# Expert pairs and feed-forward tiles in one loop, with row normalising and rounding on ScalarE

**Trace summary.** The page is one execution under the profiler, slowest core; times in us unless marked ns, Lnnn a source line. Parts: engine busy times, 40 slices in busy tenths (PEclk is TensorE's granted clock), DMA queues, the critical chain, the costliest instruction groups (busy, mean ns, idle before and its releaser), DMA issues.

```text
span 1087.1 us, 18880 instructions
## 1 busy us (share of the span) xinstructions
PE 935.1 (86%) x6538; PEld 519.7 (48%) x6538; DVE 743.1 (68%) x1637; ACT 546.5 (50%) x1517; POOL 206.0 (19%) x337
## 2 busy tenths in 40 slices
PE   0687889889999998999999999998942899569996
PEld 0344546545656564565665655664411344224442
DVE  4248896666877575778576767784421399889894
ACT  2557766766675674676667676753110221123330
POOL 1212211102221223132222121211320021101111
PEclk9989999999999998999999999999966899969999
DMA  9315645355576353555434444479349852216564
GB/s 265 84 39 117 146 108 120 96 145 127 150 171 165 108 120 86 135 124 116 113 91 117 105 108 106 105 156 189 107 120 214 165 112 49 49 24 146 131 126 97
DMA packets 305662, 131.85 MB, mean 121 GB/s; under 512 B 275232, under 2 KB 279840, under 8 KB 305568
## 3 DMA queue, kind: packets, MB, share of 16 engines
q1 hardware_dynamic: 301728, 118.03, 48.7%
q0 software_dynamic: 3840, 12.60, 3.4%
HBM read 42.76 MB, written 20.99 MB: 59 GB/s over the span
## 4 chain that ended last, share of the span: by engine, by line
PE 60%; DVE 17%; SPq 7%; ACT 6%; issue 5%; DMA 3%; POOL 2%; DVEq 1%; ACTq 0%; POOLq 0%
PE S L236 5%; PE S L238 5%; PE S L237 5%; PE QB L236 5%; PE QB L237 4%; PE QB L238 4%; PE S L644 4%; PE OUTB L236 4%; PE OUTB L237 4%; PE OUTB L238 4%; PE O L544 4%; PE O L542 4%; PE O L546 4%; SPq L430 3%; DVE P L1024 2%
## 5 line engine op out<-in xcount | busy, mean ns | idle before, releaser
L544 PE MATMUL O<-V,P 128*128 128x128 f16 x1024 | 179.2, 221 | 0.0
L542 PE MATMUL O<-V,P 128*128 128x129 f16 x1024 | 179.0, 219 | 0.0
L546 PE MATMUL O<-V,P 128*128 128x129 f16 x1024 | 178.9, 218 | 0.0
L1024 DVE TENSOR_TENSOR P<-P 128x1024 f16<-128x1024 f32 x128 | 156.8, 1225 | 4.4
L1012 DVE SCALAR_TENSOR_TENSOR QTOKR<-QB,rn,QTOKR 128x128 f16<-128x128 f32 x240 | 67.6, 344 | 119.6 <-ACT QTOKR L737 119.4
L756 ACT ACTIVATE OTOK<-O,rd 128x128 f16<-128x128 f32 x256 | 79.4, 365 | 132.9 <-DVE rd L1029 132.9
L745 ACT ACTIVATE P<-S,cst 128x1024 f32<-128x1024 f32 x128 | 140.0, 1130 | 12.0 <-PE S L238 11.5
L236 PE MATMUL QB<-WQA,XQA 128*128 128x512 f16 x240 | 93.5, 390 | 41.6 <-DVE QTOKR L1012 27.9
L1360 POOL TENSOR_SCALAR qst<-qs 128x4 f32<-128x4 f32 x64 | 18.2, 284 | 498.3 <-ACT junk L728 490.6
L544 PEld LDWEIGHTS O<-V,P 128*128 128x128 bf16 x1024 | 99.2, 97 | 7.4
L542 PEld LDWEIGHTS O<-V,P 128*128 128x128 bf16 x1024 | 98.4, 96 | 7.8 <-issue 0.3
(11 more groups left out here) (195 smaller groups left out, 1799.2 us busy)
## 6 DMA issues: line engine op xcount, KB each, us to landing
SIDE<-in_L_ffn_w_dram SPq DMA_DIRECT2D x64, 256.0 KB, 3.2
OTA<-sorted_rows SPq DMA_DIRECT2D x4, 1028.0 KB, 7.0
OTA<-in_L_attn_Wq_dram SPq DMA_DIRECT2D x4, 1024.0 KB, 11.6
SIDE<-in_L_attn_Wout_dram SPq DMA_DIRECT2D x16, 256.0 KB, 3.0
SIDE<-in_ctx_dram SPq DMA_DIRECT2D x16, 256.0 KB, 3.2
ctx_split<-SIDE SPq DMA_DIRECT2D x16, 256.0 KB, 2.7
ROWB<-in_x_dram SPq DMA_DIRECT2D x16, 256.0 KB, 3.3
w_tern<-SIDE SPq DMA_DIRECT2D x32, 128.0 KB, 2.9
```

Source lines behind the costliest of these rows:

```text
L542: nc.tensor.matmul(o, ph(g)[:, a:a + P], V[:, b % 2, j, 0:129], start=j == 0, stop=False)
L544: nc.tensor.matmul(o[:, 0:128], ph(g)[:, a:a + P], V[:, b % 2, j, 130:258], start=False, stop=False)
L546: last = nc.tensor.matmul(o, pl(g)[:, a:a + P], V[:, b % 2, j, 0:129], start=False, stop=j == NT - 1)
L1024: nc.vector.tensor_tensor(pl(g)[:, cols], P32[:, cols], ph(g)[:, cols], ALU.subtract).then_inc(p_lo, 1)
```

**Old kernel.**

| | before |
|---|---|
| median of 3 runs | 1084.36 us (1082.53 to 1085.66) |
| the profiled execution's own time | 1088.8 us |
| its span in the profile | 1087.1 us |
| PE (TensorE matmul) busy | 935.1 us, 86% |
| DVE (VectorE) busy | 743.1 us, 68% |
| ACT (ScalarE) busy | 546.5 us, 50% |
| POOL (GpSimd) busy | 206.0 us, 19% |
| mean granted TensorE clock | 0.956 of full |
| table loads of ScalarE in the whole kernel | 3, of 1.283 us each |

**Reference program.**

```python
x = x + attention(_layernorm(x))                      # 16 heads of 128, layernorm with gain at its end
h = _layernorm(x)
for e in range(4):                                    # Wg = Wu = Wd = ctx_2048[e], 512 x 512
    y = (silu(h @ W[e].T) * (h @ W[e].T)) @ W[e].T
    out = where(expert_ids == e, y, out)
x = x + out
h = _layernorm(x)
def bitlinear(x, w):
    s = 127 / clip(max(abs(x), axis=-1), EPS, None)   # one scale for each row
    xq = clip(round(x * s), -128, 127) / s
    return xq @ wq(w).T
return x + bitlinear(gelu(bitlinear(h, w1)), w2)      # 512 -> 2048 -> 512
```

**Modification.** The pair loop and the tile loop become one loop of `MIX` = 27 steps. Step j holds pair j's up product, pair j - 3's down product, tile j - 8's hidden product and tile j - 10's output product. SyncE issues four row transposes first and one in each step afterwards. ScalarE takes over the normalising pass, the two passes that round a tile's rows and the pass that writes the rounded hidden rows; GpSimd takes some small scale operations, and VectorE keeps the maxima, the pair sums and one rounding pass. To hold both stages at once, the buffers are laid out anew: the up product moves to `O`, the down product and the output product have one PSUM buffer each in place of two that alternate, and `W1T` moves to `P16`, so that its transposes are issued at the end of attention.

```diff
-        W1T = WOA[:, 0:8192].bitcast(BF16)
-        W2T = WOA[:, 8192:16384].bitcast(BF16)
+        W1T = P16[:, :].bitcast(BF16)
+        W2T = WOA[:, 0:8192].bitcast(BF16)
+        H32 = (WOA[:, 8192:12288].bitcast(F32), WOA[:, 12288:16384].bitcast(F32))
         SIL = (SIDE[:, 0:512], SIDE[:, 512:1024])
         GU = (SIDE[:, 1024:1536], SIDE[:, 1536:2048])
         GHL = (QTOKR[:, 0, :], QTOKR[:, 1, :])
         GT = P32[:, :].bitcast(F16).rearrange("p (a n) -> p a n", a=4)
-        XQ = P16[:, :].bitcast(BF16)
+        XQ = KTOK[:, :].bitcast(BF16).rearrange("p (a n) -> p a n", a=2)
         XQT = WKV[:, :].bitcast(BF16).rearrange("p (a n) -> p a n", a=4)
-        H32 = (P32[:, :], SIDE[:, :])
-        HIDQ = XQA[:, 0:4096].bitcast(BF16).rearrange("p (a n) -> p a n", a=2)
-        HQT = WQA[:, 0:4096].bitcast(BF16).rearrange("p (a n) -> p a n", a=2)
+        HIDQ = (XHLR[:, :, :].rearrange("p a n -> p (a n)").bitcast(BF16),
+                OTOK[:, :, :].rearrange("p a n -> p (a n)").bitcast(BF16))
+        HQT = (KT[:, :, :].rearrange("p a n -> p (a n)").bitcast(BF16),
+               V[:, :, :, :].rearrange("p a b n -> p (a b n)")[:, 0:2048].bitcast(BF16))
...
+
+        def tile_at(j, lag):
+            return j - lag if 0 <= j - lag < TILES else None
+
+        MIX = PAIRS + 8
...
+            w1t = W1T.rearrange("p (c h) -> p c h", c=DC)
+            for s in range(2):
+                sp.wait_ge(tern_out[s], HEADS // 2 * 16)
+            sp.wait_ge(o_ps, 2 * STEPS)
+            for p in range(4):
+                sp.dma_start_transpose(w1t[:, :, p * 512:(p + 1) * 512], w1_tern[p * 512:(p + 1) * 512, :]
+                                       ).then_inc(w1t_in, 16)
...
-            for t in range(TILES):
+            def turn_rows(t):
                 if t >= 4:
                     sp.wait_ge(ht_in[t % 4], (t // 4) * 16)
                 sp.dma_start_transpose(
...
                     sp.dma_start(X[:, t - 3:t + 1, :],
                                  sorted_rows[(t - 3) * P:(t + 1) * P, :].rearrange("(t p) n -> p t n", p=P)
                                  ).then_inc(x_sorted[t // 4], 16)
-            w1t = W1T.rearrange("p (c h) -> p c h", c=DC)
-            w2t = W2T.rearrange("p (c h) -> p c h", c=HID // P)
-            for j in range(PAIRS):
+
+            def turn_hidden(t):
+                sp.wait_ge(hq, t + 1)
+                if t >= 2:
+                    sp.wait_ge(y2_ps, t - 1)
+                sp.dma_start_transpose(HQT[t % 2].rearrange("p (j n) -> p j n", j=HID // P), HIDQ[t % 2]
+                                       ).then_inc(hqt[t % 2], 16)
+
+            def turn_gated(j):
                 sp.wait_ge(gu_lo, j + 1)
                 if j >= 4:
                     sp.wait_ge(y_ps, j - 3)
                 sp.dma_start_transpose(GT[:, j % 4, :].rearrange("p (a n) -> p a n", n=P),
                                        GHL[j % 2]).then_inc(gt[j % 4], 16)
...
 
             def turn_input(t):
                 sp.wait_ge(xq, t + 1)
                 if t >= 4:
                     sp.wait_ge(hid_ps[1], t - 3)
-                sp.dma_start_transpose(XQT[:, t % 4, :].rearrange("p (c n) -> p c n", c=DC),
-                                       XQ[:, t * D:(t + 1) * D]).then_inc(xqt[t % 4], 16)
-
+                sp.dma_start_transpose(XQT[:, t % 4, :].rearrange("p (c n) -> p c n", c=DC), XQ[:, t % 2, :]
+                                       ).then_inc(xqt[t % 4], 16)
+
+            w2t = W2T.rearrange("p (c h) -> p c h", c=HID // P)
             for t in range(4):
...
+                turn_rows(t)
+            for j in range(MIX):
+                if j + 4 < TILES:
+                    turn_rows(j + 4)
+                if tile_at(j, 9) is not None:
+                    turn_hidden(j - 9)
+                if j < PAIRS:
+                    turn_gated(j)
+                if tile_at(j, 7) is not None:
+                    turn_input(j - 7)
+                if 2 <= j < 6:
+                    a = (j - 2) * 128
+                    sp.dma_start_transpose(w2t[:, :, a:a + 128], w2_tern[a:a + 128, :]).then_inc(w2t_in, 16)
...
             def down(j):
                 e = pe.value_load(table[0:1, bass.ds(j, 1)], min_val=0, max_val=E - 1)
                 pe.wait_ge(gt[j % 4], (j // 4 + 1) * 16)
-                if j >= 2:
-                    pe.wait_ge(x3, j - 1)
+                if j >= 1:
+                    pe.wait_ge(x3, j)
                 for f in range(F // P):
                     fs = slice(f * P, (f + 1) * P)
-                    last = split_products((QB, OUTB)[j % 2][:, :], GT[:, j % 4, 0:F].bitcast(BF16)[:, fs],
+                    last = split_products(QB[:, :], GT[:, j % 4, 0:F].bitcast(BF16)[:, fs],
                                           GT[:, j % 4, F:2 * F][:, fs], expert_rows(e, 0, f),
                                           expert_rows(e, 1, f), f == 0, f == F // P - 1)
                 last.then_inc(y_ps, 1)
 
...
             def hidden(t):
+                if t == 0:
+                    pe.wait_ge(w1t_in, 64)
                 pe.wait_ge(xqt[t % 4], (t // 4 + 1) * 16)
                 for half in range(2):
                     if t >= 1:
...
                     last.then_inc(hid_ps[half], 1)
 
             def output(t):
+                if t == 0:
+                    pe.wait_ge(w2t_in, 64)
                 pe.wait_ge(hqt[t % 2], (t // 2 + 1) * 16)
-                if t >= 2:
-                    pe.wait_ge(x4, t - 1)
+                if t >= 1:
+                    pe.wait_ge(x4, t)
                 for j in range(HID // P):
-                    last = nc.tensor.matmul((OUTB, QB)[t % 2][:, :], HQT[:, t % 2, j * P:(j + 1) * P],
+                    last = nc.tensor.matmul(OUTB[:, :], HQT[t % 2][:, j * P:(j + 1) * P],
                                             W2T[:, j * D:(j + 1) * D], start=j == 0, stop=j == HID // P - 1)
                 last.then_inc(y2_ps, 1)
 
...
+            pe.wait_ge(ct_in, E * 16)
+            pe.wait_ge(pos_ready, 2)
+            for j in range(MIX):
+                if j < TILES:
+                    pe.wait_ge(ht_in[j % 4], (j // 4 + 1) * 16)
+                if j < PAIRS:
+                    up(j)
+                if 3 <= j < PAIRS + 3:
+                    down(j - 3)
+                if tile_at(j, 8) is not None:
+                    hidden(j - 8)
+                if tile_at(j, 10) is not None:
+                    output(j - 10)
...
-            for j in range(PAIRS):
+            def input_norm(t):
+                act.wait_ge(f_nm, t + 1)
+                if t >= 2:
+                    act.wait_ge(xq, t - 1)
+                nc.scalar.activation(XSR[:, t % 2, :], X[:, t, 0:D], ACT.Identity, bias=fst[:, t % 2:t % 2 + 1],
+                                     scale=fst[:, 2 + t % 2:3 + t % 2]).then_inc(fx, 1)
+
+            def input_round(t):
+                act.wait_ge(f127, t + 1)
+                nc.scalar.activation(XSR[:, t % 2, :], XSR[:, t % 2, :], ACT.Identity, bias=magic,
+                                     scale=fst[:, 6 + t % 2:7 + t % 2]).then_inc(fround, 1)
+                act.wait_ge(fround, t + 1)
+                if t >= 2:
+                    act.wait_ge(xqt[t % 4 - 2], ((t - 2) // 4 + 1) * 16)
+                nc.scalar.activation(XQ[:, t % 2, :], XSR[:, t % 2, :], ACT.Copy, bias=-MAGIC).then_inc(xq, 1)
+
+            def gated_silu(j):
                 act.wait_ge(z_ps, j + 1)
                 if j >= 2:
                     act.wait_ge(gu, j - 1)
-                nc.scalar.activation(SIL[j % 2], S[:, (j % 2) * 512:(j % 2 + 1) * 512], ACT.Silu,
+                nc.scalar.activation(SIL[j % 2], O[:, (j % 2) * 512:(j % 2 + 1) * 512], ACT.Silu,
                                      scale=1.0 / WS).then_inc(silu, 1)
+
+            def gated_high(j):
                 act.wait_ge(gu, j + 1)
                 if j >= 2:
                     act.wait_ge(gt[j % 4 - 2], ((j - 2) // 4 + 1) * 16)
                 nc.scalar.activation(GHL[j % 2][:, 0:F].bitcast(BF16), GU[j % 2], ACT.Copy
                                      ).then_inc(gu_hi, 1)
 
...
+            def hidden_gelu(t, half):
+                act.wait_ge(hid_ps[half], t + 1)
+                if half == 0:
+                    act.wait_ge(f_s1, t + 1)
                     if t >= 2:
                         act.wait_ge(hq, t - 1)
-                    nc.scalar.activation(H32[t % 2][:, half * 1024:(half + 1) * 1024],
-                                         S[:, half * 1024:(half + 1) * 1024], ACT.Gelu,
-                                         scale=fs1[:, t:t + 1]).then_inc(gelu[half], 1)
+                nc.scalar.activation(H32[t % 2][:, half * 1024:(half + 1) * 1024],
+                                     S[:, half * 1024:(half + 1) * 1024], ACT.Gelu,
+                                     scale=fs1[:, t:t + 1]).then_inc(gelu[half], 1)
+
+            def hidden_whole(t):
+                act.wait_ge(hid_round, t + 1)
+                if t >= 2:
```

(170 more changed lines are left out.)

39 lines of the change are left out of this document (removed).

**Estimate beforehand.** TensorE was taken to bound the stretch except where it stands still. From 1084.4 us the sum took 19, 15 and 4 us, added 3 of losses (1049), and took 2 for the slow clock: 1047 us, range 1035 to 1066.

**After the run.** New time over old: 0.9747, so faster.

| | before | after |
|---|---|---|
| median | 1085.01 us (1082.53 to 1086.20, 4 runs) | 1057.03 us (1055.92 to 1058.43, 4 runs) |
| ratio, 95% interval | | 0.9747, 0.9723 to 0.9771: faster |
| span of the profile | 1087.1 us | 1054.9 us |
| DVE busy | 743.1 us | 696.9 us |
| ACT busy | 546.5 us | 632.7 us |

What follows compares the result with a forecast made beforehand.

Steps and rivals of the forecast that it cites:

- queue order: First down product's 23.7 us wait behind all sixteen row transposes: four ahead, one per step, leaves 4 us and returns 19 us.
- The junction: Third window and start of the fourth, between pair and tile stages: one loop removes the idle time, 15 us back.
- VectorE's pace: Second window, VectorE busy 61.3 of 69 us: rid of normalising and rounding it has room, TensorE gets 4 us back.
- The losses: Charges against the gain, 3 us: final tile's rounding, first-layer weight transposes and jitter, 1 us each.
- final rounding on ScalarE: Final tile: its rounding on the slower engine costs 1 us.
- first layer's weight transposes: Now issued ahead of the last row loads: costs 1 us.
- jitter: In the eleven mixed steps: costs 1 us.
- slow clock: First window, TensorE clock 0.65: part of the slowness should go too, 2 us.
- four windows: TensorE's idle time from 808 to 1075 us: 20.6, 5.6, 10.9 and 7.1 us, 44 us in all.
- ScalarE keeps up: Mixed step: ScalarE needs 10 us, TensorE 12 us, so TensorE stays the bound with 2 us of slack.
- The rival: Mixed steps: ScalarE's loop exceeds TensorE's 12 us; at 16 us, eleven steps cost 44 us, about 1091 us; slower 0.02.

**Why the prediction was right, and which of its terms were not.**

**The main cause: a queue order.** The largest part of the gain is the order in which SyncE issues its transfers. Before, all sixteen row transposes and four loads of sorted rows were issued ahead of the first gate transpose, and the first down product waited 23.7 us for it. With the new order put alone into the kernel before, the kernel took 1065.23 us (ratio 0.9809): 20.7 of the 28 us, with the two stages still apart and every pass on VectorE. With the old order put back alone into the changed kernel it took 1074.28 us, 17 us slower, and the wait came back at 25.4 us. The prediction gave this term 19 us, by keeping 4 us of the wait for the round trip, and 2 us more for the clock; the waits left in the kernel with the order alone were 0.5 and 3.6 us.

**A full DMA stretch did not rule it out.** Before the change the engines' DMA share was 1.01 from 808 to 842 us, which could be read as a limit that no order can move. But what TensorE needed first was one gate transpose, and it stood last. Most row transposes were needed only steps later. With the order alone the share was as high, 1.12 from 824 to 866 us, and the wait was gone.

**The junction and VectorE's pace: larger than forecast.** The prediction expected 15 us from the junction of pair loop and tile loop, and 4 us from a VectorE that no longer sets the pace of the pairs, 19 us together. With the new order alone TensorE still stood idle for 24.3 us between 866 and 1042 us (19.4 + 4.4 + 0.4); in the changed kernel it was 0.7 us from 866 to 1008 us. So 23.6 us were there to be had, and the loop took them. The kernel before hides this: between 866 and 935 us its TensorE is busy 63.4 us, more than VectorE's 61.3, and idle only 5.6. VectorE's pace became the limit there once the pairs came earlier. The mechanism was rightly named, and the term was 4.6 us too small.

**The losses: this term failed.** The prediction charged 3 us for everything the merged loop brings with it: 1 us for the final rounding on ScalarE, 1 us for the first layer's weight transposes, 1 us for jitter. Against the kernel with the order alone the traces show 15.8 us of new idle time on TensorE, 6.8 us at the start (6.4 between 824 and 866 us, and 0.4 between the first row transpose and the first up product) and 9.0 us at the end. That leaves 7.8 of the 23.6 us, near the 8.2 us between 1065.23 and 1057.03. What was charged was small, as forecast: 0.7 us of idle time in the mixed steps, 0.6 us for the final rounding, and nothing that stands out of the spread for the first layer's transposes. The loss came from three things that the prediction put at nothing:

- The place of the second layer's weight transposes, in steps 2 to 5 in place of 6 to 9. Idle time between 824 and 866 us rose from 4.1 to 10.5 us. Of the 10.5 us, 7.2 are the first hidden product's wait for its transposed input. With these transposes put back to steps 6 to 9 alone, the kernel took 1051.48 us, 5.5 us faster, and this wait was 2.1 us. This cause is shown.
- One PSUM buffer each for the down product and the output product, in place of two that alternate. The other 3.3 us of those 10.5 are down products that wait for VectorE to empty theirs; with the order alone, which keeps two, there is no such wait. It fell to 1.1 us with the weight transposes moved. No run gave the second buffer back, so its price is read from waits only.
- The order of VectorE's program at the end (3.1 + 16.4 us idle against 10.5). In each step the residual of an old tile stands ahead of the maxima of a new one. In mid loop VectorE waits for the output product too, 13.6 us in nine times between 900 and 1003 us, and it costs nothing, because TensorE is busy all the time. In the last steps a wait of 4.9 us holds up a tile whose first half is ready, and TensorE soon needs that tile. With the order turned round in the last five steps alone the kernel took 1053.39 us, and from the start of the last hidden product to the end it was 28.7 us against 32.1 us. With the hidden row written by VectorE there too it was 28.1 us (1050.90 us in the median). With the stages apart it is 24.9 us (1038.22 to 1063.1). So order and place of the pass explain about 4 of the 9 us. In the kernel with both, TensorE still waits 3.8 us for VectorE to empty the output product's one buffer. The rest stays open.

**How the sum still came near.** The forecast was 1047 us and the kernel took 1057. The losses were 12.8 us more than charged, and the 4.6 us by which the middle was undervalued hid a part of it; that part was luck. The queue order and the slow clock together were credited with 21 us, against 20.7 measured.

**The slow clock.** Of these 21 us, 2 were for the slow clock at the start. TensorE's products start 0.43 us apart where the granted clock is 0.50 (1.2 GHz) and 0.22 us apart where it is 1.00 (2.4 GHz). From the first row transpose to the end TensorE is busy 222.5 us in the kernel before, 219.6 us with the order alone and 218.8 us in the changed kernel, for the same products. So shorter waits gave back 2.9 us of slow products, and the whole change 3.7 us. It could have been more: after its wait of 7.2 us the changed kernel's first hidden product runs at 0.50 again, and with the second layer's weight transposes moved, where that wait is 2.1 us, TensorE is busy only 213.2 us.

**One window was left out.** The prediction listed TensorE's idle time from 808 to 1075 us in four windows and left out 842 to 866 us, where it was idle for 3.9 us. The wait of 23.7 us reaches into it (822.22 to 845.93 us), which is why it is longer than the 20.6 us of the first window. No term hangs on it.

**ScalarE keeps up, as forecast.** The rival by which the time would have ended above 1084 us was a loop GELU, maximum, rounding, ScalarE's write, table load, next GELU that is longer than TensorE's step. It did not close. The forecast was 10 us on ScalarE and 12 us on TensorE for a mixed step; the trace has 10.1 and 12.1 us, and TensorE idles 0.7 us in 142. The Trainium skill, "ScalarE: Activation LUTs", section "What ACT_TABLE_LOAD costs", gives 1283 ns for a table load and adds a drain of about 1380 ns to each switch of sets. The trace agrees on the load (1.28 us) but shows no drain on either side of it: one pass ends at 929.42 us, the load starts at 929.44, and the GELU follows at 930.73. By the page's sum of 2.66 us, two switches would have made ScalarE's step 12.9 us (an estimate: 10.1 - 2.56 + 5.32) and so longer than TensorE's. The measurement decides.

**Merging with VectorE's load unchanged added nothing.** With the merged loop and the new order, but the row passes back on VectorE, the kernel took 1065.55 us, the same as 1065.23 us for the new order with the stages apart. The cost was not in the mixed steps, where TensorE was still busy 94.2 of 95 us, but in the steps after the last up product. There VectorE's chain needed 11.95 us, against 9.5 us with the passes on ScalarE. So in this loop the moved passes are worth 8.5 us. That kernel has the early weight transposes and the single buffers too; whether a merge without these two would pay with the passes on VectorE was not tried.

**What to carry to other kernels.**

Look for the longest single wait first and ask whether its transfer is late because the queue is full or because it stands behind transfers that nobody needs yet; a DMA share near 1 does not answer that. When two stages are merged into one loop, count its first and last steps on their own: the same program order that costs nothing in mid loop can set the pace in the steps where one stage is missing, and here both ends together took back 15.8 of the 23.6 us that the middle gained. Two of the repairs are small: weight transfers moved by four steps (5.5 us), and VectorE's order in the last five (3.6 us). When the merge takes away second buffers, look for waits on the remaining one.

**What was not expected of the hardware.**

- Two switches of ScalarE's tables in each of ten steps cost TensorE nothing, and each cost ScalarE its 1.28 us and no more; 21 loads took 26.9 us of ScalarE between 800 us and the end. Eleven of them stand ahead of a GELU and ten ahead of a SiLU, and none ahead of a pass that only copies, scales or adds. The Trainium skill, "ScalarE: Activation LUTs", section "Table sets: the hidden batching unit", says that cheap functions such as copy and identity are in every set, and the trace agrees.
- The same pass over a row of 2048 elements took 1.91 us on ScalarE and 1.23 us on VectorE. In the loop four passes, this one among them, were still better placed on ScalarE by 8.5 us; in the last five steps this one on VectorE made the stretch to the end 0.6 us shorter (28.7 to 28.1 us), in one profile of each.
- GpSimd's issue of a scattered store took 1.77 us in the mean in the changed kernel (28.4 us for 16) against 0.97 us before (15.5 us for 16), and about 0.98 us for the last two. Why it is longer in the loop was not tried.
- The first row transpose is issued at 803.63 us in the profile of the kernel before and at 799.67 us in that of the order alone, whose programs are the same up to there; over all eight profiles it is 799.2 to 804.2 us. A gain of 2 or 3 us in a late stage is better read from the stage's own start than from the span.
